# One inverse-root chain for two layer norms in a fused sampling, mixer and expert kernel

## What was changed

The variances of the next batch's offset norm (128 x 8) and of the last batch's first norm (128 x 9) are written side by side into one buffer `spreads` (128 x 17), and one chain of 11 steps computes all their inverse roots into `roots`. In slot 1 VectorE has one chain: the first norm's variance, the seven steps of the offset norm up to its variance, the common root steps, and the two steps that hand the first norm's scale and bias to ScalarE. The six offset steps after the root are slot 2's. Before, slot 1 had the first norm as one chain and, from its middle on, ten steps of the offset norm as another. The second norm keeps its own root. At the start and in the last batches, where only one of the two is there, the chain runs on that part of the buffer.

```diff
@@ -114,11 +114,13 @@
     return not isinstance(b, int) or 0 <= b - LAG[stage] < BATCH
 
 
-OFFSET_STEPS = 33
+OFFSET_STEPS = 22
+ROOT_STEPS = 11
 CORNER_STEPS = 4
 SHARES = 2
 SUM_SHARES = 2
-NORM_STEPS = 26
+NORM_STEPS = 15
+NORM1_STEPS = 2
 ROUTE_STEPS = 19
 
 
@@ -182,8 +184,10 @@
         o3 = sb("o3", [P, TILES, OFFCH])
         o4 = sb("o4", [P, TILES, OFFCH])
         s8a = sb("s8a", [P, TILES])
-        s8c = sb("s8c", [P, TILES])
         s8d = sb("s8d", [P, TILES])
+        spreads = sb("spreads", [P, TILES + TOKT])
+        roots = sb("roots", [P, TILES + TOKT])
+        root_u = sb("root_u", [P, TILES + TOKT])
         hT = sb("hT", [P, P])
         pix = sb("pix", [P, TILES * POINTS, 2])
         low = sb("low", [P, TILES * POINTS, 2])
@@ -258,6 +262,7 @@
         pA_full = sem("pA_full")
         qo_ready = sem("qo_ready")
         offset_step = sem("offset_step")
+        root_step = sem("root_step")
         gelu_arg = sem("gelu_arg")
         gelu_exp = sem("gelu_exp")
         off_h = sem("off_h")
@@ -976,7 +981,7 @@
 
 
 
-            def offset_norm(b, par):
+            def offset_spread(b, par):
 
                 step = Steps(b * OFFSET_STEPS, 0)
 
@@ -1003,11 +1008,20 @@
                 chain(V.tensor_reduce(s8d[:], o2[:], AX.X, ALU.add))
                 yield
                 dve.wait_ge(offset_step, step.count())
-                chain(V.tensor_scalar(s8a[:], s8d[:], 1.0 / OFFCH, EPS, ALU.mult, ALU.add))
-                yield
-                yield from rsqrt(step, offset_step, s8c[:], s8d[:], s8a[:])
-                dve.wait_ge(offset_step, step.count())
-                chain(V.tensor_tensor(o1[:], o1[:], s8c[:].unsqueeze(2).to_broadcast(hidden_shape), ALU.mult))
+                chain(V.tensor_scalar(spreads[:, 0:TILES], s8d[:], 1.0 / OFFCH, EPS, ALU.mult, ALU.add))
+                assert step.n == 7
+                yield
+
+            def offset_norm(b):
+
+                step = Steps(b * OFFSET_STEPS, 7)
+
+                def chain(ins):
+                    ins.then_inc(offset_step, 1)
+                    step.next()
+
+                dve.wait_ge(root_step, (b + 1) * ROOT_STEPS)
+                chain(V.tensor_tensor(o1[:], o1[:], roots[:, 0:TILES].unsqueeze(2).to_broadcast(hidden_shape), ALU.mult))
                 yield
                 dve.wait_ge(offset_step, step.count())
                 chain(V.tensor_tensor(o1[:], o1[:], lng[:].unsqueeze(1).to_broadcast(hidden_shape), ALU.mult))
@@ -1023,7 +1037,7 @@
                 yield
                 dve.wait_ge(offset_step, step.count())
                 V.tensor_tensor(o2[:], o2[:], o1[:], ALU.mult).then_inc(gelu_arg, 1)
-                assert step.n == 23
+                assert step.n == 12
                 yield
 
             def offset_gelu(b):
@@ -1031,16 +1045,16 @@
                 dve.wait_ge(gelu_exp, b + 1)
                 V.tensor_scalar(o3[:], o3[:], 1.0, None, ALU.add).then_inc(offset_step, 1)
                 yield
-                dve.wait_ge(offset_step, b * OFFSET_STEPS + 24)
+                dve.wait_ge(offset_step, b * OFFSET_STEPS + 13)
                 V.reciprocal(o3[:], o3[:]).then_inc(offset_step, 1)
                 yield
-                dve.wait_ge(offset_step, b * OFFSET_STEPS + 25)
+                dve.wait_ge(offset_step, b * OFFSET_STEPS + 14)
                 V.tensor_tensor(o4[:], o1[:], o3[:], ALU.mult).then_inc(off_h, 1)
                 yield
 
             def positions(b, par):
 
-                step = Steps(b * OFFSET_STEPS, 25)
+                step = Steps(b * OFFSET_STEPS, 14)
 
                 def chain(ins):
                     ins.then_inc(offset_step, 1)
@@ -1184,23 +1198,48 @@
                         V.bn_aggr(mv2[:, t, :], stats2[:, t, :]).then_inc(stat2_done, 1)
                         yield
 
-            def norm_scale(s, k, mv):
-
-                step = Steps(s * NORM_STEPS, 13 * k)
-                dve.wait_ge((stat1_done, stat2_done)[k], 2 * (s + 1) * TOKT)
-                V.tensor_scalar(ve[:], mv[:, :, 1], EPS, None, ALU.add).then_inc(norm_step, 1)
+            def norm1_spread(s):
+
+                dve.wait_ge(stat1_done, 2 * (s + 1) * TOKT)
+                V.tensor_scalar(spreads[:, TILES:], mv1[:, :, 1], EPS, None, ALU.add).then_inc(norm_step, 1)
+                dve.wait_ge(norm_step, s * NORM_STEPS + 1)
+                V.tensor_copy(mark[:], spreads[:, TILES:TILES + 1]).then_inc(var_ready, 1)
+                yield
+
+            def joint_roots(b, offsets, norm1):
+
+                step = Steps((b + 1) * ROOT_STEPS, 0)
+                first = 0 if offsets else TILES
+                last = TILES + TOKT if norm1 else TILES
+                if offsets:
+                    dve.wait_ge(offset_step, (b + 1) * OFFSET_STEPS + 7)
+                if norm1:
+                    dve.wait_ge(norm_step, (b - 1) * NORM_STEPS + 1)
+                yield from rsqrt(step, root_step, roots[:, first:last], root_u[:, first:last], spreads[:, first:last])
+                assert step.n == ROOT_STEPS
+
+            def norm1_scale(b, s):
+
+                dve.wait_ge(root_step, (b + 2) * ROOT_STEPS)
+                V.tensor_copy(rstd[0][:], roots[:, TILES:]).then_inc(norm_step, 1)
+                yield
+                V.scalar_tensor_tensor(nmr[0][:], mv1[:, :, 0], -1.0, roots[:, TILES:], ALU.mult, ALU.mult).then_inc(norm_ready, 1)
+                yield
+
+            def norm2_scale(s):
+
+                step = Steps(s * NORM_STEPS, NORM1_STEPS)
+                dve.wait_ge(stat2_done, 2 * (s + 1) * TOKT)
+                V.tensor_scalar(ve[:], mv2[:, :, 1], EPS, None, ALU.add).then_inc(norm_step, 1)
                 step.next()
-                if k == 0:
-
-                    dve.wait_ge(norm_step, step.count())
-                    V.tensor_copy(mark[:], ve[:, 0:1]).then_inc(var_ready, 1)
                 yield
                 yield from rsqrt(step, norm_step, y0[:], ny[:], ve[:])
                 dve.wait_ge(norm_step, step.count())
-                V.tensor_copy(rstd[k][:], y0[:]).then_inc(norm_step, 1)
+                V.tensor_copy(rstd[1][:], y0[:]).then_inc(norm_step, 1)
                 step.next()
-                yield
-                V.scalar_tensor_tensor(nmr[k][:], mv[:, :, 0], -1.0, y0[:], ALU.mult, ALU.mult).then_inc(norm_ready, 1)
+                assert step.n == NORM_STEPS
+                yield
+                V.scalar_tensor_tensor(nmr[1][:], mv2[:, :, 0], -1.0, y0[:], ALU.mult, ALU.mult).then_inc(norm_ready, 1)
                 yield
 
             def scan(s, c):
@@ -1348,18 +1387,18 @@
                 s, f, g = b - 1, b - 2, b - 3
                 S = active("sampling", b)
                 top = route_top(f)
-                norm = offset_norm(b + 1, 1 - par)
                 chunk = lambda c: range(c * CT, (c + 1) * CT)
                 return [
-                    ([gate_units(g, 1, (0, 1))] * R + [norm_scale(f, 1, mv2)] * E,
+                    ([gate_units(g, 1, (0, 1))] * R + [norm2_scale(f)] * E,
                      [],
                      [norm1_stats(s, 1 - par, (TILES - 1, TILES))] * M,
                      [gate_units(g, 1, (2,))] * R),
-                    ([norm_scale(s, 0, mv1)] * M,
+                    ([run(*[norm1_spread(s)] * M, *[offset_spread(b + 1, 1 - par)] * nxt,
+                          *[joint_roots(b, nxt, M)] * (nxt or M), *[norm1_scale(b, s)] * M)],
                      [finish(g, 1 - par, 1)] * R,
-                     [some(norm, 10)] * nxt,
+                     [],
                      []),
-                    ([norm] * nxt,
+                    ([offset_norm(b + 1)] * nxt,
                      [],
                      [gate_units(g, 2, (0, 1))] * R,
                      [route_shift(f)] * E + [gate_units(g, 2, (2,))] * R),
@@ -1398,7 +1437,9 @@
 
             def start():
                 drain([weight_corners(0)])
-                drain([offset_norm(0, 0)])
+                drain([offset_spread(0, 0)])
+                drain([joint_roots(-1, True, False)])
+                drain([offset_norm(0)])
                 drain([offset_gelu(0)])
                 drain([positions(0, 0)])
                 drain([weight_corners(1)])
```

## The program it belongs to

```python
# sampling (x: 16 x 64 x 128 x 128)
q_feat = bilinear_sample(feature_map, ref)               # 1024 x 64
queries = q_feat @ W_q.T
h = gelu(layer_norm(q_feat @ W_o1 + b_o1, ln_g, ln_b))   # 1024 x 16: the offset norm
off = (h @ W_o2 + b_o2) * 4.0                            # 8 points per query
sampled = bilinear_sample(feature_map, ref + off * scale)
out = attention(queries, sampled @ W_k.T, sampled @ W_v.T)
# token stream (16 x 1101 x 64)
h = concatenate([out, txt], axis=1)
h = h + lds(layernorm(h))                                # the first norm
h = h + moe(layernorm(h))                                # the second norm
```

## Baseline

| what | before |
|---|---|
| time, median of 3 | 1683.78 us |
| profiled execution: time, span | 1683.14 us, 1681.3 us |
| VectorE (DVE) busy | 1362.5 us, 81%, 4066 instructions |
| TensorE (PE) busy | 1366.6 us, 81% |
| ScalarE (ACT) busy | 720.5 us, 43% |
| GpSimd (POOL) busy | 1103.2 us, 66% |
| chain that ended last | POOL 32%, PE 22%, issue 21%, DVE 18%, ACT 4%, DMA 3% |

### One profiled run, no edit

One profiled execution on the slowest core, in us unless ns is written; L12 is line 12 of the kernel. 1 busy time (PEld: TensorE's weight loads), 2 busy tenths in 40 slices (PEclk: granted clock), 3 DMA queues, 4 the chain that ended last, 5 costly groups with the idle time before them and its releaser, 6 DMA issues.

```text
span 1681.3 us, 29174 instructions
## 1 busy us (share of the span) xinstructions
PE 1366.6 (81%) x8672; PEld 1090.2 (65%) x8672; DVE 1362.5 (81%) x4066; ACT 720.5 (43%) x1937; POOL 1103.2 (66%) x1036
## 2 busy tenths in 40 slices
PE   2345677988889888989889888988888888989897
PEld 1345575767667676767667666767667576867564
DVE  3487888989898988989797988989898898988422
ACT  0212335354544536354544535453544535453532
POOL 2777777776767677776757677676767677672000
PEclk9967788999999999999899999999999999999999
DMA  4333433343333334243333334233333333231000
GB/s 126 106 113 95 124 93 125 93 109 107 94 114 99 117 94 127 79 119 100 101 103 100 109 95 130 75 103 112 101 103 98 118 92 108 80 104 39 5 6 9
DMA packets 75337, 160.70 MB, mean 96 GB/s; under 512 B 38689, under 2 KB 40225, under 8 KB 72993
## 3 DMA queue, kind: packets, MB, share of 16 engines
q0 software_dynamic: 49152, 134.28, 27.4%
q1 hardware_dynamic: 26016, 24.39, 4.7%
HBM read 154.09 MB, written 4.51 MB: 94 GB/s over the span
## 4 chain that ended last, share of the span: by engine, by line
POOL 32%; PE 22%; issue 21%; DVE 18%; ACT 4%; DMA 3%; DVEq 1%; SPq 0%; POOLq 0%; ACTq 0%
POOL G L415 32%; PE pA L441 4%; PE ring L577 3%; PE kv L473 3%; DMA G<-in_fm_rows,idx 3%; PE ring L598 3%; PE ring L586 2%; DVE g L1114 2%; PE ring L573 2%; DVE av L1144 2%; DVE G L1101 2%; DVE states L1215 1%; ACT G L767 1%; DVE prodk L1119 1%; DVE prodv L1137 1%
## 5 line engine op out<-in xcount | busy, mean ns | idle before, releaser
L415 POOL DMA_INDIRECT G<-in_fm_rows,idx x1024 | 1095.9, 1070 | 422.9 <-issue 307.3
L473 PE MATMUL kv<-wkv,sT 128*128 128x128 f32 x2048 | 289.8, 300 | 130.6 <-DVE prodv L1137 121.0
L473 PEld LDWEIGHTS kv<-wkv,sT 128*128 128x128 f32 x2048 | 267.5, 211 | 168.2 <-DVE prodv L1137 157.0
L1101 DVE TENSOR_TENSOR G<-G,w 128x1024 f32<-128x1024 f32 (+1 forms) x256 | 269.7, 1054 | 41.6 <-DMA G<-in_fm_rows,idx 41.5
L767 ACT ACTIVATE G<-G,w 128x64 f32<-128x64 f32 x640 | 161.2, 334 | 238.8 <-DMA G<-in_fm_rows,idx 238.7
L821 ACT ACTIVATE a<-ring,b 128x384 f32<-128x384 f32 x288 | 165.4, 579 | 180.4 <-PE ring L577 106.2
L573 PE MATMUL ring<-X,w 128*128 128x384 f32 x288 | 127.1, 547 | 81.0 <-ACT a L821 29.9
L1114 DVE TENSOR_TENSOR g<-G 128x512 f32<-128x512 f32 x256 | 174.6, 683 | 0.6 <-ACT G L767 0.6
L758 ACT ACTIVATE sT<-tbank 128x512 f32<-128x512 f32 x256 | 137.1, 585 | 77.6 <-PE tbank L462 77.3
L462 PE MATMUL tbank<-ident,g 128*128 128x128 f32 x1024 | 143.9, 283 | 28.3 <-DVE g L1114 28.3
L462 PEld LDWEIGHTS tbank<-ident,g 128*128 128x128 f32 x1024 | 123.6, 148 | 46.7 <-DVE g L1114 32.6
(11 more groups left out here) (134 smaller groups left out, 2102.3 us busy)
## 6 DMA issues: line engine op xcount, KB each, us to landing
qc<-in_qcorn SPq DMA_DIRECT2D x16, 1024.0 KB, 5.7
G<-in_fm_rows,idx POOLq DMA_INDIRECT x1024
out<-fin SPq DMA_DIRECT2D x32, 96.0 KB, 2.3
corner_w<-in_wtab SPq DMA_DIRECT2D x1, 1024.0 KB, 6.9
out<-fin SPq DMA_DIRECT2D x16, 64.0 KB
w<-in_w_in SPq DMA_DIRECT2D x2, 192.0 KB, 2.6
H<-in_txt SPq DMA_DIRECT2D x16, 19.2 KB
out<-fin SPq DMA_DIRECT2D x16, 19.2 KB
```

Source lines behind the costliest of these rows:

```text
L415: nc.gpsimd.indirect_dma_start(out=G[:, t, k * 4 * CH:(k + 1) * 4 * CH], out_offset=None, in_=fm_rows, in_offset=bass.IndirectOffsetOnAxis ...
L473: mm = nc.tensor.matmul(kv[:, k, :], sT[t % 2][:, k, :], wkv[:], start=True, stop=True)
L1101: V.tensor_tensor(view, view, w4[par][:, t, at:to].unsqueeze(2).to_broadcast([P, to - at, CH]), ALU.mult).then_inc(g_weighted, 1)
```

## Expected

Batch period bound by VectorE's path from first gathered tiles to slot 4's index write; per batch +0.9 - 0.4 + 0.4 - 1.46 = about -0.55 us, -8 us over 15 batches, less 1 us of gain: 1677 us, range 1663 to 1690.

## On the chip

New time over old: 1.0108, so slower.

The kernel became slower. Its median is 1701.61 us (four runs, 1697.57 to 1705.15) against 1683.82 us before (four runs), a ratio of 1.0108 with a 95% interval of 1.0081 to 1.0135. Repeated later beside other runs of the kernel before, the same kernel took 1701.0 us against 1678.83 us, a ratio of 1.0139 (1.0112 to 1.0167). The forecast was 1677 us.

A forecast was written before the change was run, and what follows sets the result against it.

The forecast's parts named there:

- the move of the six steps in slot 2: Slot 2: root steps traded for wider ones among the fills, +0.4 us per batch; the serial tail disappears, -1.46 us.
- a tail in one dependent chain: Slot 1 on VectorE: twelve dependent steps at 0.19 us each, 2.3 us instead of 1.43 us, +0.9 us per batch.
- fewer steps between the large instructions: Slot 1 on VectorE: the fills between the large instructions lose root steps, estimated at -0.4 us per batch.
- the eleven steps in 1.43 us: Slot 1 tail before the change: two chains taking turns, 0.13 us a step though half were the wider ones.
- 1.8 us per batch: VectorE: the eleven removed root instructions counted by their durations, 27 us in all; the prediction did not expect that much.
- The rival named for the slower side: Slot 1: early queries wait stalls VectorE about 1 us, delaying TensorE and probabilities; +0.5 us per batch, 1691 us; slower 0.22.
- 15 batches: Whole kernel: the count by which about -0.55 us per batch became -8 us.
- the forecast gain of 8 us: Whole kernel: about -0.55 us per batch from slots 1 and 2, before 1 us off for the early queries request.

## Looking back

### Why the prediction was wrong

The forecast was 1677 us, faster by 0.4%; the kernel took 1701.6 us, 1.1% slower, outside the range of 1663 to 1690 us.

**The main cause.** TensorE's clock fell once more per batch, in slot 2. Six steps of 128 columns (0.23 to 0.29 us each) that had stood at the end of slot 2 moved ahead of VectorE's product with the attention weights (`prodv`), which frees the PSUM banks for TensorE's next projection. The product starts 5.64 us into the slot instead of 5.00 us. TensorE is also further ahead with its other work, as slot 1 has a longer tail: TensorE ends the router logits 4.1 us into the slot instead of 4.7 us. So it idles 2.14 to 2.40 us ahead of the projection instead of 0.95 to 1.20 us. Around the end of that idle time its granted clock went from 1.00 to 0.50 (1.2 GHz) for some 3 us, and the projection, three transposes and a gate product took 4.68 us instead of 3.02 us from first start to last end, 1.66 us more. VectorE waits for the last of them. With six spare matmuls, whose results nobody reads, put into the gap the clock stayed up there and slot 2 fell from 13.73 to 12.09 us: 1.64 us per batch. With most of the six steps put behind the product instead, and TensorE's work left as it was, it idled 1.19 to 1.47 us, the projection took 2.05 us again, and the kernel took 1669.97 us, 0.55% faster than before and about 31 us faster than the change as made. Slot 2 gave 1.9 us per batch of that; the rest lay in slots 0 and 1 and is not explained.

The Trainium skill, "TensorE: Matmul & The Clock Gate", section "HAM oscillation — how this bites in real kernels", describes such a loop, in which TensorE waits at the same place in each round, is throttled, and starts each next burst at half rate. The trace agrees that it comes in every round, in 12 batches of 12, with the granted clock at 0.50. It differs in the start of the burst: in 10 of the 12 the projection began at 1.00, and the clock fell up to 1.1 us into it.

**The step that missed it.** The prediction counted the move of the six steps in slot 2 as +0.4 us of VectorE time ahead and -1.46 us at the end, -1.06 us in sum. As VectorE time that was nearly right: once the clock is kept up, slot 2 is 0.90 us shorter than before (12.09 against 12.99 us). What it left out is what TensorE does while the product comes later. It took the durations of TensorE's matmuls as fixed and so put the clock at nothing; it cost 1.64 us per batch.

**Slot 1 was undersized.** Predicted were +0.9 us for a tail in one dependent chain and -0.4 us for fewer steps between the large instructions, +0.5 us in sum. Measured: +0.93 us, on average over 11 batches. The tail gave +1.12 us (2.58 instead of 1.46 us), as a dependent step starts 0.21 us after the one before, not 0.19 us, and the first of them takes 0.40 us. The steps saved between the large instructions gave -0.37 us, as estimated. The other +0.17 us lies ahead of the product: it starts 7.69 us into the slot in most batches of both kernels, but 6.9 to 7.0 us into it in three of the kernel before. Such early batches occur with the change too (7.0 us in two batches when it was run again), so this part may be chance. That the order of the steps lengthens this slot was shown on the kernel before: its two chains run one behind the other, with no step removed and six spare matmuls on TensorE, made slot 1 1.56 us longer and brought the kernel to 1715.44 us; slot 3, where TensorE's clock fell in most batches of that run, was 0.5 us longer too. One reading behind the tail's estimate was wrong as well: of the eleven steps in 1.43 us two were wide ones, not half.

**Right: the eleven removed instructions were worth nothing.** The prediction didn't believe in their 1.8 us per batch, because two chains that take turns hide in each other. With the eleven put back as a second chain that takes turns with the first, the kernel took 1703.8 us against 1701.6 and 1701.0 us without them: two steps start every 0.21 to 0.22 us, the pace of one. The Trainium skill, "VectorE: DVE Perf Modes", section "Rules for kernel authors", advises for chained instructions to keep their number small. Here the number made no difference of more than a few microseconds as long as each had an independent partner, so the measurement decides.

**The rival named for the slower side was not it.** It had an early wait for the queries (0.6 us on average) delay the probabilities. The wait came, and was hidden: the product starts no later than 7.69 us into slot 1 in both kernels, and 7.0 us into it in batches that have the early wait too.

**The sum.** Slots 1 to 4 take 51.77 us instead of 50.16 us: +0.93 us for slot 1, -0.90 us for slot 2, +1.64 us for the clock, and -0.06 us for slots 3 and 4 together. The prediction counted 15 batches; the two norms share their root 14 times, and 14 times 1.6 us is 23 us. 18 and 22 us were measured in two comparisons. With the clock kept up by the spare matmuls these slots took 50.16 us, as before the change, so that even then the forecast gain of 8 us was not in them.

**What stays open.** With the clock kept up by six spare matmuls per batch the whole kernel gained 9 us, not the 24 us forecast for that run. The trace places the rest in slot 0, which was 0.8 us longer: ScalarE waited 0.4 us more there for gathered tiles, and TensorE's clock was at 0.50 for 6.2 us per batch instead of 4.3 us. Which of the two came first was not tried. In the kernel before four extra matmuls per batch cost 0.32% (0.01% to 0.64%), so part of it may be their own cost. What decides whether the clock falls also stays open, for the length of the idle time alone does not: in slot 3 of the kernel before TensorE idled 2.15 to 2.21 us in 12 batches and the clock fell in 3; with the chains in series and six spare matmuls it idled as long there and the clock fell in 11.

### What to carry to other kernels

Before small work is moved ahead of an instruction that another engine waits for, look at how long that engine idles there already. At this place TensorE kept its full clock behind 1.2 us of idle time, and behind 2.1 us it lost half its rate for some 3 us, in every batch; at another place of the same kernel 2.2 us cost it the clock in only 3 batches of 12. So read the granted clock at the place itself and don't go by a length alone. Put such work behind the releasing instruction. Short dependent steps cost their start-to-start pace (0.21 us here), not their share of busy time, so merging the two interleaved chains saved no time here, and putting chains in series lost it.

### What the runs showed that was not expected

- TensorE's clock fell around idle times of only 2.13 to 2.46 us in slot 2, with logits of 96 columns as the last work ahead of them, in all 12 batches of each of three runs (the change as made, twice, and with the eleven steps put back); around 0.95 to 1.47 us at the same place it never did. Around 2.12 to 2.21 us in slot 3 it fell in 3 of 12 batches of the kernel before, in 4 with four spare matmuls added, and in 11 with the chains in series.
- The second of two dependent VectorE instructions of 0.16 to 0.18 us starts 0.20 to 0.22 us after the first, with 9 or 17 columns alike, and an independent one in between cost nothing that could be measured.
- In every kernel, before and after alike, slot 7 is some 2.6 us longer in batches 5, 7, 9 and 11, counted from 0 (13.2 instead of 10.5 us, or 13.3 instead of 10.8 us), and the profile shows VectorE waiting there for nothing it can name. In the code batches 4 to 13 are a loop with two batches in its body, and these four are the ones behind which a pass jumps back; batch 13, the end of the last pass, has 10.5 us. No run changed the loop, so the cause is not shown.
